# Two attention layers in one launch: another order of the second layer's stages and other PSUM banks

**Trace summary.** One profiled execution on the slowest core, in us unless ns is written; L12 is line 12 of the kernel. 1 busy time (PEld: TensorE's weight loads), 2 busy tenths in 40 slices (PEclk: granted clock), 3 DMA queues, 4 the chain that ended last, 5 costly groups with the idle time before them and its releaser, 6 DMA issues.

```text
span 44.1 us, 1691 instructions; the slowest of 8 cores (41.7 to 44.1 us)
## 1 busy us (share of the span) xinstructions
PE 39.2 (89%) x717; PEld 27.4 (62%) x717; DVE 27.6 (63%) x82; ACT 18.3 (41%) x45; POOL 14.5 (33%) x44
## 2 busy tenths in 40 slices
PE   2996999999985999999999999999999989999800
PEld 1330924785774968975889649888656957765400
DVE  1828048074499999980487397589929935929510
ACT  0846930003559739336642200305881296332200
POOL 4298063999940000000000327138730055000000
PEclk9999999999999999999999999999999999999999
DMA  0278550000000000000000000000000000000131
GB/s 0 26 245 66 164 155 0 0 0 0 0 0 15 0 0 0 0 15 0 0 7 0 0 15 0 0 0 0 0 15 0 0 0 0 15 0 0 31 103 45
DMA packets 1254, 1.01 MB, mean 23 GB/s; under 512 B 384, under 2 KB 1248, under 8 KB 1248
## 3 DMA queue, kind: packets, MB, share of 16 engines
q1 hardware_dynamic: 1104, 0.82, 8.4%
q10 hardware_dynamic: 144, 0.10, 0.7%
HBM read 0.72 MB, written 0.20 MB: 21 GB/s over the span
## 4 chain that ended last, share of the span: by engine, by line
PE 68%; DVE 12%; DMA 6%; ACT 5%; issue 2%; SPq 1%; DVEq 0%
PE ps L612 60%; DVE top L474 6%; DMA xin<-in_x 6%; PE ps L765 4%; ACT v L370 3%; ACT p L374 2%; DVE qx L484 2%; PE ps L786 2%; PE ps L699 2%; DVE y L542 2%; DVE qa L481 1%; DVE stats L437 1%; SPq L243 1%; DVEq L471 0%
## 5 line engine op out<-in xcount | busy, mean ns | idle before, releaser
L612 PE MATMUL ps<-const-bfloat16-1.0 128*128 128x512 bf16 x23 | 9.4, 520 | 0.9 <-PEq L922 0.9
L263 POOL TENSOR_TENSOR rs<-mv,power 96x1 f32<-96x1 f32 x4 | 2.2, 549 | 14.7 <-DVE mv L447 14.7
L612 PEld LDWEIGHTS ps<-const-bfloat16-1.0 128*128 128x128 bf16 x23 | 2.7, 130 | 3.6 <-issue 3.5
L474 DVE TENSOR_REDUCE top<-ps 128x6 f32<-128x384 f32 x8 | 3.9, 552 | 0.6 <-PE ps L612 0.6
L612 PE MATMUL ps<-kx,q 32*32 32x120 f32 (+1 forms) x192 | 4.2, 289 | 0.0
L278 POOL COPY vx<-v 60x512 f32<-60x512 f32 x4 | 2.5, 625 | 3.7 <-ACT v L370 3.6
L612 PE MATMUL ps<-vx,p 128*64 128x18 f32 x96 | 3.5, 212 | 0.0
L612 PEld LDWEIGHTS ps<-vx,p 128*64 128x64 f32 x96 | 3.2, 137 | 0.5 <-issue 0.2
L511 DVE TENSOR_REDUCE top<-ps 128x8 f32<-128x480 f32 x4 | 2.6, 652 | 1.3 <-PE ps L612 1.3
L612 PEld LDWEIGHTS ps<-kx,q 32*32 32x32 f32 (+1 forms) x192 | 2.8, 112 | 1.0 <-issue 0.8
L358 ACT ACTIVATE p<-ps 128x768 f32<-128x768 f32 x4 | 3.1, 802 | 0.7 <-PE ps L612 0.7
(11 more groups left out here) (84 smaller groups left out, 75.6 us busy)
## 6 DMA issues: line engine op xcount, KB each, us to landing
late_s<-in_late SPq DMA_DIRECT2D x1, 241.0 KB, 4.6
xin<-in_x SPq DMA_DIRECT2D x2, 96.0 KB, 2.5
next_s<-in_next SPq DMA_DIRECT2D x1, 162.0 KB, 4.4
early_s<-in_early ACTq DMA_DIRECT2D x1, 98.0 KB, 2.8
out_dram<-y SPq DMA_DIRECT2D x1, 96.0 KB, 1.7
out_dram<-y SPq DMA_DIRECT2D x2, 48.0 KB, 1.6
hot_s<-in_hot SPq DMA_DIRECT2D x1, 4.0 KB, 3.9
pen_s<-in_pen SPq DMA_DIRECT2D x1, 7.5 KB, 3.9
```

Source lines behind the costliest of these rows:

```text
L263: pool.tensor_tensor(rs[layer][i][:, :], mv[layer][i][:, 1:2], power[:, :], ALU.pow).then_inc(rstd[layer][i], 1)
L474: ins = dve.tensor_reduce(top0[:, i, pw, w, :, D0:SLOTS * HEAD_ROWS:HEAD_ROWS], s, AX.X, ALU.max)
L612: return pe.matmul(out_, lhsT, rhs, start=start, stop=stop)
```

**Starting point.**

| what | value |
|---|---|
| device time, median of 2 runs | 47.82 us (47.67 to 47.96) |
| device time of the profiled execution | 46.05 us |
| its span on the slowest core (all cores) | 44.1 us (41.7 to 44.1) |
| TensorE (PE) busy | 39.2 us, 89% of the span |
| VectorE (DVE) busy | 27.6 us, 63% |
| ScalarE (ACT) busy | 18.3 us, 41% |
| GpSimd (POOL) busy | 14.5 us, 33% |
| chain that ended last | PE 68%, DVE 12%, DMA 6%, ACT 5% |
| fillers (bf16 128x512) over the whole kernel | 23, 9.4 us |
| granted TensorE clock of the eight cores | 0.991 to 1.0 |

**Computes.**

```python
# x: (16, 96, 16, 16). Two pre-normalized residual attention layers.
def _gn(v, G=32, eps=1e-05):            # group norm: 32 groups of 3 channels
    g = v.reshape(B_, G, C_ // G, H_, W_)
    m = jnp.mean(g, axis=(2, 3, 4), keepdims=True)
    s = jnp.var(g, axis=(2, 3, 4), keepdims=True)
    return ((g - m) / jnp.sqrt(s + eps)).reshape(v.shape)

def L0(x):                              # 12 heads of 8, windows of 8x8 pixels
    q, k, v = windows(split(einsum('bchw,oc->bohw', x, w_qkv) + b_qkv))
    attn = softmax(einsum('bhwqd,bhwkd->bhwqk', q, k) * 8 ** -0.5)
    o = einsum('bhwqk,bhwkd->bhwqd', attn, v)
    return einsum('bchw,oc->bohw', image(o), w_proj) + b_proj

def L1(x):                              # 8 heads of 16, each pixel sees its 3x3 neighbours
    q, k, v = conv1x1(x, Wq), *split(conv1x1(x, Wkv))
    dots = stack([einsum('bhdxy,bhdxy->bhxy', q, k_pad[..., i:i+H, j:j+W]) for i, j in 3x3]) * 16 ** -0.5
    attn = softmax(dots, axis=-1)       # zero padding takes part in the softmax
    out = sum(attn[w] * v_pad[..., i:i+H, j:j+W] for w, (i, j) in 3x3)
    return conv1x1(out, Wo) + bo

x = x + L0(_gn(x))
x = x + L1(_gn(x))
```

**Modification.** The second layer's banks are laid out anew: both images' values use one bank, the transposed weights of a chunk lie in one bank (the last chunk of image 1 still in two), and `pt1_done` has one semaphore for each chunk. On ScalarE the exponentials stand ahead of the copies of the values, and of the queries of image 1. The transpose copy of image 0's second chunk goes from ScalarE to VectorE, that of image 1's first chunk from VectorE to ScalarE. At the end of the first layer, the statistics and normalization of image 0 stand ahead of the last division and residuals of image 1. On TensorE the lists are put in another order, and nine late fillers become three.

```diff
@@ -167,14 +167,18 @@
             return (bank(0, 1), bank(1, 3))[i][:, 0:PIX]
 
         def values_bank1(i):
-            return (bank(0, 0), bank(0, 3))[i]
-
-        def two_banks1(i, c):
-            owner, b = ((0, 2), (1, 0))[c] if i == 0 else ((0, 0), (1, 2))[c]
-            return ps[owner][:, b * BANK:(b + 2) * BANK].rearrange("p (b f) -> p b f", b=2)
+            return bank(0, 3)
+
+        def score_bank1(i, c, g):
+            return (((bank(0, 2), bank(0, 3)), (bank(1, 0), bank(1, 1))), ((bank(0, 0), bank(0, 1)), (bank(1, 2), bank(1, 3))))[i][c][g]
 
         def scores1(i, c):
-            return two_banks1(i, c)[:, :, 0:BLOCKS * KEYS]
+            first = ((2, 0), (0, 2))[i][c]
+            return ps[c][:, first * BANK:(first + 2) * BANK].rearrange("p (g f) -> p g f", g=2)[:, :, 0:BLOCKS * KEYS].rearrange("p g (u k) -> p g u k", u=BLOCKS)
+
+        def turned1(i, c, s):
+            at = score_bank1(1, 1, s)[:, 0:PIX] if (i, c) == (1, 1) else score_bank1(i, c, 0)[:, s * PIX:(s + 1) * PIX]
+            return at[0:KEY_ROWS, :]
 
         def weighed(i, s):
             n = ROW_GROUPS * WIDE
@@ -224,9 +228,9 @@
         out_full, res_done = layers("out_full"), layers("res_done")
         place_in, hots_done, far_done = sem("place_in"), sem("hots_done"), sem("far_done")
         q1_done, k1_done, v1_done = sems("q1_done"), sems("k1_done"), sems("v1_done")
-        halo_done, v1_copied, pt1_first_done = sems("halo_done"), sems("v1_copied"), sems("pt1_first_done")
+        halo_done, v1_copied, pt1_last_done = sems("halo_done"), sems("v1_copied"), sem("pt1_last_done")
         scored1, top1_done, less1_done, p1_done = sems("scored1"), sems("top1_done"), sems("less1_done"), sems("p1_done")
-        p1_turned, pt1_done, outs1_full = sems("p1_turned"), sems("pt1_done"), sems("outs1_full")
+        p1_turned, pt1_done, outs1_full = sems("p1_turned"), [[sem(f"pt1_done_{i}_{c}") for c in range(CHUNKS)] for i in range(MINE)], sems("outs1_full")
         inv1_done, att1_done, att1_turned, on1_done = sems("inv1_done"), sems("att1_done"), sems("att1_turned"), sems("on1_done")
 
         DVE_FILLS, POOL_CONST, POOL_TOP, POOL_EDGE = 5, 2, 3, 17
@@ -376,11 +380,11 @@
 
             def copy_turned1(i, c):
                 act.wait_ge(p1_turned[i], BANDS * (c + 1))
-                act.activation(pt1[i][:, c, :, :, :].rearrange("p s g q -> p s (g q)"), two_banks1(i, c)[0:KEY_ROWS, :, 0:PIX], ACT.Copy).then_inc(pt1_done[i], 1)
+                act.activation(pt1[i][:, c, :, :, :].rearrange("p s g q -> p (s g q)"), score_bank1(i, c, 0)[0:KEY_ROWS, :], ACT.Copy).then_inc(pt1_done[i][c], 1)
 
             def copy_turned_first1():
                 act.wait_ge(p1_turned[1], BANDS * (CHUNKS - 1) + 1)
-                act.activation(pt1[1][:, 1, 0, :, :].rearrange("p g q -> p (g q)"), two_banks1(1, 1)[0:KEY_ROWS, 0, 0:PIX], ACT.Copy).then_inc(pt1_first_done[1], 1)
+                act.activation(pt1[1][:, 1, 0, :, :].rearrange("p g q -> p (g q)"), turned1(1, 1, 0), ACT.Copy).then_inc(pt1_done[1][1], 1)
 
             def copy_on1(i, part=0):
                 first, last = parts(i)[part]
@@ -416,15 +420,15 @@
             copy_on0(1, 0)
             copy_on0(1, 1)
             queries1(0)
+            exponentials1(0, 0)
             values1(0)
-            exponentials1(0, 0)
             queries1(1)
             copy_turned1(0, 0)
             exponentials1(0, 1)
+            exponentials1(1, 0)
             values1(1)
-            exponentials1(1, 0)
-            copy_turned1(0, 1)
             exponentials1(1, 1)
+            copy_turned1(1, 0)
             copy_turned_first1()
             copy_on1(0)
             copy_on1(1, 0)
@@ -508,20 +512,20 @@
 
             def maxima1(i, c):
                 dve.wait_ge(scored1[i], c + 1)
-                dve.tensor_reduce(top1[i][:, c, :, :], scores1(i, c).rearrange("p g (u k) -> p g u k", u=BLOCKS), AX.X, ALU.max).then_inc(top1_done[i], 1)
+                dve.tensor_reduce(top1[i][:, c, :, :], scores1(i, c), AX.X, ALU.max).then_inc(top1_done[i], 1)
 
             def lowered1(i, c):
                 dve.wait_ge(top1_done[i], c + 1)
-                dve.tensor_tensor(less1[i][:, c, :, :, :], scores1(i, c).rearrange("p g (u k) -> p g u k", u=BLOCKS),
+                dve.tensor_tensor(less1[i][:, c, :, :, :], scores1(i, c),
                                   top1[i][:, c, :, :].unsqueeze(3).broadcast_to([128, 2, BLOCKS, KEYS]), ALU.subtract).then_inc(less1_done[i], 1)
 
             def copy_turned1(i, c):
                 dve.wait_ge(p1_turned[i], BANDS * (c + 1))
-                dve.tensor_copy(pt1[i][:, c, :, :, :].rearrange("p s g q -> p s (g q)"), two_banks1(i, c)[0:KEY_ROWS, :, 0:PIX]).then_inc(pt1_done[i], 1)
+                dve.tensor_copy(pt1[i][:, c, :, :, :].rearrange("p s g q -> p (s g q)"), score_bank1(i, c, 0)[0:KEY_ROWS, :]).then_inc(pt1_done[i][c], 1)
 
             def copy_turned_last1():
                 dve.wait_ge(p1_turned[1], BANDS * CHUNKS)
-                dve.tensor_copy(pt1[1][:, 1, 1, :, :].rearrange("p g q -> p (g q)"), two_banks1(1, 1)[0:KEY_ROWS, 1, 0:PIX]).then_inc(pt1_done[1], 1)
+                dve.tensor_copy(pt1[1][:, 1, 1, :, :].rearrange("p g q -> p (g q)"), turned1(1, 1, 1)).then_inc(pt1_last_done, 1)
 
             def divide1(i, part=0):
                 first, last = parts(i)[part]
@@ -575,14 +579,14 @@
             divide0(0, 1)
             residual0(0, 0)
             channel_stats1(0, 0)
-            divide0(1, 0)
             residual0(0, 1)
             channel_stats1(0, 1)
+            divide0(1, 0)
+            group_stats(1, 0)
             divide0(1, 1)
-            group_stats(1, 0)
+            normalize1(0)
             residual0(1, 0)
             channel_stats1(1, 0)
-            normalize1(0)
             residual0(1, 1)
             channel_stats1(1, 1)
             keys1(0)
@@ -597,9 +601,9 @@
             lowered1(1, 0)
             maxima1(1, 1)
             lowered1(1, 1)
-            copy_turned1(1, 0)
+            copy_turned1(0, 1)
+            copy_turned_last1()
             divide1(0)
-            copy_turned_last1()
             divide1(1, 0)
             divide1(1, 1)
             residual1(0)
@@ -722,21 +726,22 @@
                     pe.wait_ge(res_done[0][1], 1)
                     pe.wait_ge(on0_done[1], 1)
                 if (i, c) == (1, 0):
-                    pe.wait_ge(v1_copied[0], 1)
+                    pe.wait_ge(k1_done[0], 1)
+                    pe.wait_ge(q1_done[0], 1)
                 if (i, c) == (1, 1):
                     pe.wait_ge(k1_done[1], 1)
                     pe.wait_ge(q1_done[1], 1)
                 for g in range(2):
-                    mm(scores1(i, c)[:, g, :].rearrange("p (u k) -> p u k", u=BLOCKS), hots[:, :, :].rearrange("p t q -> p (t q)"),
+                    mm(score_bank1(i, c, g)[:, 0:BLOCKS * KEYS].rearrange("p (u k) -> p u k", u=BLOCKS), hots[:, :, :].rearrange("p t q -> p (t q)"),
                        far[:, :].unsqueeze(1).broadcast_to([PLACES, BLOCKS, KEYS]), start=True, stop=False)
 
             def project_values1(i):
                 wv = const["wv1"][0:C, :].rearrange("p (g e d) -> p e g d", g=ROW_GROUPS, e=HEADS_UP)
                 n = ROW_GROUPS * D1
                 if i == 0:
-                    pe.wait_ge(k1_done[0], 1)
+                    pe.wait_ge(less1_done[0], 1)
                 else:
-                    pe.wait_ge(pt1_done[0], 1)
+                    pe.wait_ge(v1_copied[0], 1)
                 for s in range(BANDS):
                     pe.wait_ge(halo_done[i], 2 * (s + 1))
                     for t in range(TILES):
@@ -754,7 +759,7 @@
                         r, col = corner(s, t)
                         for g in range(2):
                             rows, at = slice(ROWS * (2 * c + g), ROWS * (2 * c + g + 1)), s * HEADS_UP * KEYS
-                            ins = mm(scores1(i, c)[QUERIES * t:QUERIES * (t + 1), g, at:at + HEADS_UP * KEYS].rearrange("p (e a b) -> p e a b", e=HEADS_UP, a=HR),
+                            ins = mm(score_bank1(i, c, g)[QUERIES * t:QUERIES * (t + 1), at:at + HEADS_UP * KEYS].rearrange("p (e a b) -> p e a b", e=HEADS_UP, a=HR),
                                      q1[i][rows, s, t, :], kx1[i][rows, :, r:r + HR, col:col + HC], start=False, stop=s == BANDS - 1)
                 ins.then_inc(scored1[i], 1)
 
@@ -762,18 +767,16 @@
                 pe.wait_ge(p1_done[i], c + 1)
                 for s in range(BANDS):
                     for g in range(2):
-                        ins = pe.transpose(two_banks1(i, c)[0:KEY_ROWS, s, g * 128:(g + 1) * 128], p1[i][:, c, g, s, 0:KEY_ROWS], const["ident"])
+                        ins = pe.transpose(turned1(i, c, s)[:, g * 128:(g + 1) * 128], p1[i][:, c, g, s, 0:KEY_ROWS], const["ident"])
                     ins.then_inc(p1_turned[i], 1)
 
             def weigh1(i, c):
                 pe.wait_ge(v1_done[i], HEADS_UP)
                 if i == 1:
```

(40 more changed lines are left out.)

**Outcome.** Change in run time: +8.1%.

| | before | changed |
|---|---|---|
| device time, median | 46.20 us (45.81 to 47.96, 10 runs) | 50.26 us (49.36 to 52.79, 11 runs) |
| ratio to before, 95% interval | | 1.0805 (1.0728 to 1.0882) |
| profiled execution, its span | 46.05 us, 44.1 us | 49.64 us, 47.6 us |
| granted TensorE clock of the cores, mean over the span | 0.991 to 1.0 | 0.880 to 0.892 |

The change makes the kernel 8% slower. The two runs that gave 47.82 us ahead of the prediction lie at the upper end of what the kernel before does (disturbed executions among them); the ratio leaves such executions out on both sides.

A forecast was written before the change was run, and what follows sets the result against it. TensorE hardly ever idles, so the vector and scalar stages' release of it was taken to count. 0.85 us gained, nearly all given back, then 0.5 to 0.9 us off the end: about 0.6 us, giving 47.2 us, range 46.5 to 48.1.

The forecast's parts named there:

- the price and chance of the clock: Rival: uncovered idle stretches lower TensorE's clock for part of the second layer, 1.5 us or more, about 48.8 us; slower 0.14.
- The one stretch that it named: Second layer, near 31.5 us: 0.7 us of idle TensorE that fillers had covered, given as one possible cause of a lower clock.
- the prediction's rival: Idle stretches once covered by fillers bring TensorE's clock down in the second layer, about 48.8 us; slower by over 2% 0.14.
- First term: First layer's end: image 0's statistics and normalization come earlier, so its scores start at about 27.15 instead of 28.03, 0.85 us gained.
- Middle term: Second layer: value copy behind exponentials, ahead of image 1's queries; its first scores at 32.25 against 32.32, nearly all 0.85 us lost.
- End term: Kernel's end: last weighing starts near 37.5 against 39.06, last residual near 40.75 to 40.85; 0.5 to 0.9 us off.
- the 0.6 us at full clock: Whole kernel: the forecast's summed gain of about 0.6 us, or 1.3%, from the new order.
- the 0.07 in hand: Middle of the second layer: the gain left at image 1's first scores, forecast at 32.25 us against 32.32 before.

**Why the prediction was wrong.**

**The outcome and its main cause.** The forecast was 47.2 us from 47.82, a gain of 1.3%; measured were 50.26 us against 46.20, 8% slower. The cause is TensorE's granted clock. Early in the second layer it fell to half (the 1.2 GHz level instead of 2.4) and stayed there for about 10 us on each of the eight profiled cores, and 94 of 96 core-executions (one core in one execution) show it by a mean clock of at most 0.90; these are called fallen below. With two full filler products (0.61 us) put ahead of image 1's key projection, and nothing else, no core of 80 had so low a mean (the two lowest were 0.955 and 0.957) and the kernel took 46.22 us: what happens at that one place accounts for all of the loss. The forecast also started from a median of 47.82 us of two runs, 1.6 us above the median of ten.

**What in the change does it.** The change puts image 0's values behind image 1's key and query projections. Before, they stood right after image 0's scores. Now the scores (64 products on 32 rows and 32 columns), two exclusion products and a wait of 0.35 us follow one another with no dense work between, and no filler had ever stood there. Moving the values and their copy in this way in the kernel before, with all its fillers, was enough to drop the clock on at least two cores in each of six executions, and the kernel took 52.22 us. Taking the six fillers out of the kernel before without moving anything gave 47.25 us, with 3 of 40 core-executions fallen: without those fillers the clock falls now and then, in the new order nearly always.

**The step that failed most: the price and chance of the clock.** The prediction named the way, idle stretches that fillers used to cover bringing the clock down, gave slower a chance of 0.14, and priced it at 48.8 us. The one stretch that it named, 0.7 us ahead of image 1's scores, did no harm: with the clock held by two full fillers further up, TensorE waits there for 0.40 us at a clock of 1.0. The place that mattered lay about 3 us earlier, at the wait for image 1's normalization, where image 0's values and not a filler had stood. The prediction used that wait in its sum and did not weigh it for the clock. The price was too low as well, 1.5 us or more against the 4.06 us by which the medians differ: after a fall the clock did not come back with the next busy stretch, it stayed at half for 10 us with TensorE busy 6.00 of 6.00 us in the middle of it. Values products took 1.97 us for 1.15, transposes 1.11 for 0.65, scores 1.05 for 0.65: 1.6 to 1.7 times as long each.

**And not idleness alone.** Covering the wait for the same time with two products that use 32 rows and 32 columns gave 50.39 us and 24 of 32 core-executions fallen, though TensorE was busy for 2.00 of 2.00 us. Full products, 128 by 128, of the same length held the clock. So covering idle time, on which the prediction's rival rested, doesn't by itself keep the clock up; in this place it took full products. Whether rows, columns or both matter the runs don't tell, and the thin cover left more cores unfallen than no cover (8 of 32 against 2 of 96), so the wait may have its share. The Trainium skill, "TensorE: Matmul & The Clock Gate", section "What's actually happening", says that the gate follows how busy TensorE has recently been, and gives 1.2 and 2.4 GHz as its two levels. The trace agrees on the levels (0.50 and 1.00). If busy is read as the profile's busy row, it disagrees: with the thin cover the row stood at 2.00 of 2.00 us before and while the clock fell, and the measurement decides.

**First term: 0.85 us gained at image 0's scores, measured 0.27.** The sign was right. Counted from the start of the first layer's first weighing of values, as all distances here, the scores start at 10.70 us instead of 10.97. Image 0's keys are projected 0.64 us earlier (8.76 instead of 9.40), not 1.05 or so as the forecast had it, and two exclusion products (0.37 us) that stood ahead of the projections now stand between them and the scores, beside image 1's statistics (0.68 us), which stood there before as well.

**Middle term: nearly all of it given back behind the value copy. Right in size, in part right in its reason.** With the clock held by the fillers, image 1's first scores start 15.74 us behind the first weighing, against 15.26 before: the gain of 0.27 turns into a loss of 0.48, so 0.75 us are given back, and 0.78 were forecast (0.85 less 0.07). The copy order explains 0.46 us of it: with the query copy ahead of the value copy the scores start at 15.28 us, and the end comes 0.46 us earlier. The other 0.29 us is given back even then, when TensorE goes from the transposes into the scores without a wait. That the two add up to the forecast size is in part luck.

**End term: 0.5 to 0.9 us off the end, thanks to an earlier last weighing. The size nearly held from where it started, but its starting point didn't, and its reason is doubtful.** With the clock held by the fillers, the end comes 24.89 us behind the first weighing, against 24.98: 0.09 us off. Since image 1's scores start 0.48 us late there, the rest of the kernel regains 0.57 us, close to what the forecast asked of it (0.5 to 0.9 us less the 0.07 in hand). The last weighing ends 0.97 us earlier (21.50 instead of 22.47 us), and then 3.39 us pass to the end where 2.51 did: image 0's output projection waits 0.47 us for its copy and stands ahead of image 1's transposes, which come at 40.00 us although their divisions are done at 39.40. The prediction saw that. What is missing of the 0.6 us at full clock is about the first term's shortfall of 0.58 us. The reasons given were the earlier exponentials, the shared copies and four fillers gone. The last alone goes far: in the kernel before without the six fillers, nothing moved, the way from image 1's first scores to the end took 9.21 us (24.46 - 15.25) on a core at full clock, against 9.72 before and 9.15 in the new order with the clock held. That leaves about 0.06 us for the new order there, if the two effects add, which no run shows.

**Still open.** Why the same kernel falls on one core and not on another in the same execution (3 of 40 core-executions without the six fillers, 27 of 48 with the values moved alone). The runs show where full products help (right behind the scores and exclusion products) and where they don't (some 3 us ahead of that), and no more. Two falls lie outside this account. Without the six fillers, the profiled core fell near 27.9 us, right behind image 0's scores, with no wait there and with the values following. With both full fillers ahead of image 1's keys and the query copy first, one core fell in the first layer, near 24.5 us, though TensorE had been busy for 1.92 of the 2.00 us from 22 to 24.

**What to carry to other kernels.**

Ask of every reordering what dense TensorE work (products on many rows and columns of the array) it takes out from between thin products, not only whether TensorE stays busy; a values projection may have been holding the clock while it did its job. Fillers are tied to a place: when stages move, put them again where thin products and a wait now meet, and make them use the full array. Elsewhere they cost: without the six late ones the kernel before ended 0.52 us earlier on cores that kept their clock. Look at the granted clock of all cores before explaining a slower kernel by its waits.

**What the runs showed of the hardware that was not expected.**

- Products on 32 rows and 32 columns of the array, 512 columns long, keep TensorE busy in the profile for 0.60 us and don't hold its clock (24 of 32 core-executions at 0.90 or less); two of 128 by 128 and 0.61 us did (0 of 80). The Trainium skill, "TensorE: Matmul & The Clock Gate", section "Architectural detail: the array is 16× 32×32, not 1× 128×128", describes the array as 16 sub-arrays of 32 by 32; by that description a product on 32 rows and 32 columns covers one of them. Whether that has to do with the clock no run here shows.
- A wait alone needn't cost the clock: TensorE stood idle for 0.48 us near 13.6 us in the kernel before, with a clock of 1.0 throughout, more than the 0.35 us ahead of the fall on core 7 of the changed kernel.
- The half clock lasts. Core 0 of the changed kernel fell between 29.4 and 29.6 us and rose between 39.6 and 40.0. In the kernel with two full fillers ahead of image 1's keys and the query copy ahead of the value copy, core 0 fell near 24.5 us, well before it reached those fillers, and rose near 45, and its span was 51.0 us where the other seven had 41.2 to 43.7. Over ten executions of that kernel 3 of 80 core-executions fell, and one fallen core sets the time of the whole chip: the execution with the core at 51.0 us took 53.01 us.
